# Four PSUM banks for the experts' outputs, and VectorE's sums one expert later

## The edit

Output layers of experts 0 to 3 keep banks 5 and 7. From expert 4 on they go round four banks: 5, 7, 4, 6 (banks 4 and 6 held the transposed tokens, the bias product, the biases and the gates before). The wait of an output layer is now for the sum of whichever expert last had its bank. On VectorE, steps 2 to 5 sum the expert two behind, step 6 sums none, steps 7 to 15 sum the expert three behind, and three sums in place of two are left after the last step. The number of products, sums and bytes is the same.

```diff
-    R2, NPH, NPY = 14, 4, 2
+    R2, NPH, NPY = 14, 4, 4
...
-        py = [k.banks[0:T2, j, 0:C] for j in (5, 7)]
+        OUT_BANKS = (5, 7, 5, 7) + tuple((5, 7, 4, 6)[e % NPY] for e in range(NPY, E))
+
+        def py(e):
+
+            return k.banks[0:T2, OUT_BANKS[e], 0:C]
+
+        def last_in_bank(e):
+
+            return max([n for n in range(e) if OUT_BANKS[n] == OUT_BANKS[e]], default=None)
...
-                dve.scalar_tensor_tensor(k.x[:], py[e % NPY], gates[:, e:e + 1], k.x[:], ALU.mult, ALU.add).then_inc(folded, 1)
+                dve.scalar_tensor_tensor(k.x[:], py(e), gates[:, e:e + 1], k.x[:], ALU.mult, ALU.add).then_inc(folded, 1)
...
-                if s >= 2:
+                if 2 <= s < 2 + NPY:
                     fold(s - 2)
+                if s > 2 + NPY:
+                    fold(s - 3)
                 activate(s)
-            fold(E - 2)
-            fold(E - 1)
+            for e in range(E - 3, E):
+                fold(e)
...
-                wait(pe, folded, e - NPY + 3 if e >= NPY else 0)
+                wait(pe, folded, 0 if last_in_bank(e) is None else last_in_bank(e) + 3)
                 for t in range(NI):
-                    ins = pe.matmul(py[e % NPY], aT[e % 3][:, t, :], w2[e % R2][:, t, :], start=t == 0, stop=t == NI - 1)
+                    ins = pe.matmul(py(e), aT[e % 3][:, t, :], w2[e % R2][:, t, :], start=t == 0, stop=t == NI - 1)
```

## The computation

```python
E, I, TOP_K = 16, 256, 4
t = norm(x)                                  # 112 tokens x 256 per core
logits = t @ gate_w.T + gate_b
G = softmax of the 4 best logits of each token, 0 for the other experts
h = einsum('mh,eoh->emo', t, w1) + b1        # 512 wide, for every expert
a, b = minimum(h[..., ::2], 7), clip(h[..., 1::2], -7, 7)
act = a * sigmoid(1.702 * a) * (b + 1)
y = einsum('emi,edi->emd', act, w2) + b2
out = x + einsum('me,emd->md', G, y)
```

## Where the time went without the edit

| what | value |
|---|---|
| median of 3 runs | 394.13 us (392.06 to 394.41) |
| profiled execution, its own time | 391.4 us |
| its span, slowest of 8 cores | 389.6 us (the others from 388.0) |
| granted TensorE clock, mean of each core | 0.985 to 0.994 |
| TensorE products busy | 366.6 us (94% of the span) |
| VectorE busy | 232.1 us (60%) |
| ScalarE busy | 204.2 us (52%) |
| GpSimd busy | 120.9 us (31%) |

### One profiled run, no edit

How to read it: one execution, slowest core, us unless ns; L and a number is a source line. 1 busy time by engine, 2 the same in 40 slices (tenths; PEclk the granted TensorE clock), 3 DMA queues, 4 the chain that set the end, 5 groups by cost and what they waited for, 6 DMA issues and landing times.

```text
span 389.6 us, 6055 instructions; the slowest of 8 cores (388.0 to 389.6 us)
## 1 busy us (share of the span) xinstructions
PE 366.6 (94%) x2116; PEld 303.1 (78%) x2116; DVE 232.1 (60%) x597; ACT 204.2 (52%) x417; POOL 120.9 (31%) x111
## 2 busy tenths in 40 slices
PE   7599999998999999989799999999999989899996
PEld 6166776886756776767689999997999979789994
DVE  2786946553693758762654465337345555478786
ACT  1255665643867776752778567358556673131110
POOL 2324647666445363763003021003110152200000
PEclk9899999999999999998999999999999999999999
DMA  7996251820853330018597524334335279999000
GB/s 165 280 252 181 82 172 33 247 71 0 191 150 119 108 109 2 26 54 172 111 206 176 133 70 120 80 79 104 120 99 158 66 219 273 343 325 326 25 1 12
DMA packets 21149, 53.18 MB, mean 136 GB/s; under 512 B 2800, under 2 KB 7936, under 8 KB 20992
## 3 DMA queue, kind: packets, MB, share of 16 engines
q1 hardware_dynamic: 21120, 52.80, 48.4%
HBM read 52.58 MB, written 0.21 MB: 136 GB/s over the span
## 4 chain that ended last, share of the span: by engine, by line
PE 68%; DMA 7%; ACT 7%; DVE 6%; issue 6%; POOL 4%; SPq 1%; DVEq 0%; POOLq 0%; ACTq 0%
PE banks L1415 13%; PE banks L207 12%; PE banks L1393 11%; PE banks L1639 7%; PE banks L1401 5%; PE banks L1648 4%; DMA c_stage<-proj_w_dram 4%; PE banks L956 4%; DMA stageT<-ctxT_dram 2%; PE banks L618 2%; PE banks L653 2%; ACT c_P L1238 2%; DMA inv_dev<-deviation_rows 1%; POOL spare L518 1%; PE banks L647 1%
## 5 line engine op out<-in xcount | busy, mean ns | idle before, releaser
L1347 DVE TENSOR_TENSOR PT_lo<-banks,PT_hi 125x512 fp32r<-125x512 f32 x42 | 27.7, 686 | 36.4 <-ACT PT_hi L1251 36.3
L1415 PE MATMUL banks<-PT_hi,c_c_hi 125*128 125x256 f32 (+1 forms) x144 | 44.4, 308 | 0.9 <-ACT c_UT L1264 0.8
L1415 PE MATMUL banks<-PT_lo,c_c_hi 125*128 125x256 f32 (+1 forms) x144 | 43.3, 301 | 0.0
L1415 PE MATMUL banks<-PT_hi,c_c_lo 125*128 125x256 f32 (+1 forms) x144 | 43.3, 300 | 0.0
L1251 ACT ACTIVATE PT_hi<-banks 125x512 fp32r<-125x512 f32 x42 | 23.9, 596 | 36.4 <-PE banks L1401 36.4
L191 DVE TENSOR_REDUCE kss<-sq 125x4 f32<-125x512 f32 x48 | 32.4, 681 | 15.0 <-ACT sq L165 14.7
L1308 POOL TENSOR_TENSOR c_c_lo<-sq,c_c_hi 125x768 fp32r<-125x768 f32 x8 | 14.7, 1842 | 77.8 <-ACT c_c_hi L1284 77.8
L165 ACT ACTIVATE sq<-banks 125x512 f32<-125x512 f32 x48 | 28.8, 600 | 15.7 <-PE banks L207 15.5
L183 POOL TENSOR_TENSOR krs<-kss,mhalf 125x16 f32<-125x16 f32 x12 | 35.8, 2980 | 1.0
L1393 PE MATMUL banks<-cT_hi,q_hi 128*128 128x500 f32 x84 | 34.9, 415 | 0.6 <-ACT rows L222 0.6
L1393 PE MATMUL banks<-cT_hi,q_lo 128*128 128x500 f32 x84 | 33.4, 397 | 0.0
(11 more groups left out here) (273 smaller groups left out, 875.8 us busy)
## 6 DMA issues: line engine op xcount, KB each, us to landing
w<-w_dram SPq DMA_DIRECT2D x24, 512.0 KB, 5.5
stageT<-ctxT_dram SPq DMA_DIRECT2D x15, 250.0 KB, 5.9
w_in_q<-w_dram SPq DMA_DIRECT2D x7, 512.0 KB, 6.0
d_w<-w_dram SPq DMA_DIRECT2D x14, 256.0 KB, 13.0
d_w<-w_dram SPq DMA_DIRECT2D x6, 512.0 KB, 14.1
sq<-ctx_dram SPq DMA_DIRECT2D x8, 375.0 KB
stageT<-proj_w_dram SPq DMA_DIRECT2D x9, 256.0 KB, 6.0
spare<-attn_wo_dram SPq DMA_DIRECT2D x4, 512.0 KB, 5.8
```

Source lines behind the costliest of these rows:

```text
L1347: dve.tensor_tensor(k.PT_lo[0:TT_C, at[0], at[1], :], turned_at(i, r), k.PT_hi[0:TT_C, at[0], at[1], :].bitcast(F32), ALU.subtract).then_i ...
L1415: ins = pe.matmul(mixed_at(n, kc), c[:, j, kc * 128:(kc + 1) * 128], p[0:TT_C, slots(n), j, :], start=j == 0 and t == 0, stop=j == NT_C - ...
```

## Measured

The kernel needs nearly the same time, 0.42% less.

The kernel after the change takes 391.56 us in the median of 22 executions, the kernel before 393.33 us in as many beside them. The ratio is 0.9958, 95% interval 0.9946 to 0.9970, which is 1.65 us (1.2 to 2.1 us) less. (Medians are over all executions; ratios leave out those in which some cores ran long at a lower clock.)

A forecast was written before the change was run, and what follows sets the result against it. TensorE bounds the steady steps at 2.64 us, so only the end gains: its last four output layers run back to back, ending at 385.29 in place of 386.84, 1.55 us less. Forecast 392.5 us, range 390.6 to 394.2.

The forecast's parts named there:

- The steady steps: Experts' steady steps: TensorE sets the pace at 2.64 us; removing VectorE's 0.39 us wait shortens no step.
- The place of the gain: End of the experts' part: VectorE's last clip starts about 381.85, not 383.41; TensorE's last four output layers run back to back.
- The step that was off: Last output layer: VectorE's way allows a start at 384.15, TensorE is free at 384.42, so it ends at 385.29.
- The forecast of 1.55 us: End of the last output layer: moves from 386.84 to 385.29, 1.55 us earlier; nothing before step 6 moves.
- The other side: VectorE's reads meet TensorE's writes, fail to get ahead; third sum adds 0.4 us, 395.5 us; over 1% slower: chance 0.02.

## Review

### Why the prediction was right, and where a step of it was off

In each step TensorE makes a hidden layer (1.77 us) and an output layer (0.87 us). VectorE clips a hidden layer, sums an earlier expert's output into x, and makes the product that the expert's output layer waits for.

**The steady steps.** The prediction said that TensorE sets the pace there, 2.64 us a step, and that VectorE's waits of 0.39 us could go without a gain. That held: steps are 1.77 + 0.87 us before and after, and VectorE's 0.39 us did not go away but moved, from ahead of its sum to ahead of its clip, once it had caught up. With the sums switched to three behind at step 12 in place of step 6, six more steps ran in the old order, and the kernel took 392.05 us, ratio 0.9956 (0.9938 to 0.9975) to the kernel before, against 0.9958 for the whole change.

**The place of the gain.** It said that the gain lies in the last four output layers. That held, and this is the main cause of the measured outcome: before, VectorE began its last clip 1.60 us after the last hidden layer, since it had been held back by sums that waited for TensorE, and output layer 15 waited for it. After, it begins 0.04 us after, and the time from the last hidden layer to the end of the last output layer falls from 5.03 to 3.47 us. These 1.56 us account for the measured gain, 1.65 us (1.2 to 2.1). With the sums switched to three behind only at step 14, VectorE's last clip began 0.84 us late, that time was 4.27 us, and the ratio was 0.9981 (0.9958 to 1.0003).

**Banks or order.** The prediction didn't split the two halves of the change. With the four banks alone the kernel took 393.82 us, ratio 1.000 (0.9980 to 1.0021), and the time from the last hidden layer to the end of the last output layer was 5.04 us. With the later sums alone, in two banks, it took 392.97 us, ratio 0.9973 (0.9951 to 0.9994), and that time was 4.09 us: output layer 14 waited 0.41 us for the sum that had to free its bank, and restarting cost a little more. So the later sums bring 0.94 of the 1.56 us by themselves, and the banks 0.62 us, which they don't bring without them. That TensorE and VectorE shared two banks cost nothing apart from waits on semaphores. The Trainium skill, "PSUM — Partial Sum Buffer", section "PSUM bank collisions raise a hardware error", says that the chip neither arbitrates nor stalls when two engines meet in the same 32 partitions of a bank, and that semaphores should keep them apart. No run here shows such a meeting, since in every kernel semaphores order the output layer and the sum that share a bank. What the runs show is that with four banks and the old order a step still took 2.64 us, and the operations of VectorE were as long as before to 1 ns.

**The step that was off.** The prediction had the last output layer able to start at 384.15, by way of VectorE's product, and TensorE free for it at 384.42, a margin of 0.27 us. There is no such margin. An output layer takes 1.13 us from its first weight load to its end; 0.87 is the distance from the end of one to the end of the next in the stream, in which the loads run 0.26 us ahead. So the first load has to start 0.26 us before TensorE is free, and the two ways from the last hidden layer to the end are equally long. On TensorE it is four output layers, 3.47 us in the chain. By way of VectorE it is 0.04 to the clip, 1.47 from the clip to the sum, 0.39 to the product, 0.44 to the first weight load and 1.13 for the layer, together 3.47 us. The profile shows it as a wait of the last weight load for the product, 0.16 us, with no gap in the products. The forecast of 1.55 us came out as both ways happened to end at the same time, which was luck; had VectorE been a little later, the forecast would have been too low by that much. The switch at step 14 shows it: its last clip came 0.80 us later than after the change (0.84 against 0.04), and the end of the last output layer came 0.80 us later too (4.27 against 3.47), where a margin of 0.27 us would have taken up a part. The way by VectorE, 3.43 us from the clip on, gives all three: 1.60 + 3.43 = 5.03 us before, 0.84 + 3.43 = 4.27 us with the late switch, and 0.04 + 3.43 = 3.47 us after. The Trainium skill, "TensorE: Matmul & The Clock Gate", section "Step-by-step: what each phase is for", says that in a stream the end of one product overlaps the start of the next, while one that stands alone pays for its passage through the array. The trace agrees in direction: a layer adds 1.13 us to the chain where it starts by itself and 0.87 us in the stream. But the 0.26 us between them are not the passage alone, as the 1.13 us hold the first weight load, about 0.18 us (four loads are busy for 0.70 us).

**The other side.** The way to a slower kernel was that VectorE's reads meet TensorE's writes at another moment and take longer, so that it fails to get ahead and the third sum at the end costs 0.4 us. VectorE did get ahead, and its reads took no longer (a clip 329 against 326 ns, a sum 478 against 484). Three sums at the end cost nothing: two of them fit into the 1.2 us between the product and the end of the last output layer, and VectorE still idled 0.23 us ahead of the last. The cost is there one sum further on: with four sums left after the last step, the last output layer ended just as early (3.45 us after the last hidden layer, by the same reading as with three), but the last sum ended 4.18 us after it in place of 3.98 us.

**The size.** Forecast were 392.5 us, and 1.55 us less than before; measured were 391.56 us and 1.65 us less. Most of the distance between the two times is that the kernel before took 393.33 us beside it and not 394.13 us.

### What to carry to other kernels

An engine with slack in every steady step can still set the end: look at where it stands when the other engine's long work runs out, and count how far its last operation is behind its input (1.60 us here), not how busy it is. The lead only has to exist at that point. One changed step brought the lag here from 1.60 to 0.84 us, and three brought it to 0.04. More buffers help only where the order of work makes use of them. Work that is put off must fit into the gaps that are left: here three sums did, and a fourth ended 0.20 us later in the profile, which is too little for the measured times to show.

### What was not expected

The same output layer adds 1.13 us to the chain where its weight load had to wait and 0.87 us in the stream, so a stop of TensorE costs its length and up to 0.26 us more. It did so even where TensorE had hardly stopped: before the change output layer 14 began 0.01 us after the one ahead of it had ended, and took the 1.13 us. The two layers behind a stop of 0.41 us took 1.97 us in the chain, against 1.73 us for two in the stream. And VectorE's idle time per step stayed 0.39 us when its cause changed: it is the step of 2.64 us less VectorE's own 2.25 us, whichever wait it is put down to.
